# Linear attention on Trainium2: biases and an identity folded into products, gelu read from PSUM, work moved from VectorE to GpSimd and ScalarE

**Trace summary.** How to read it: one execution, slowest core, us unless ns; L and a number is a source line. 1 busy time by engine, 2 the same in 40 slices (tenths; PEclk the granted TensorE clock), 3 DMA queues, 4 the chain that set the end, 5 groups by cost and what they waited for, 6 DMA issues and landing times. The chain is left out here.

```text
span 3347.8 us, 47605 instructions
## 1 busy us (share of the span) xinstructions
PE 2826.6 (84%) x16804; PEld 1845.9 (55%) x16836; DVE 2471.8 (74%) x5355; ACT 1355.8 (40%) x2077; POOL 1443.6 (43%) x1584
## 2 busy tenths in 40 slices
PE   5888888769999999999956787534999999999992
PEld 2544544424444444444423555422889999999982
DVE  4888888768888888888717988757675666666663
ACT  2444444326666666666634444200221212222123
POOL 0223333312433432443338888613455555555434
PEclk8999999869999999999977777655999999999996
DMA  2222223274544454544211222221343343333226
GB/s 86 101 101 101 101 101 113 85 152 86 97 87 89 86 101 78 99 99 69 53 61 62 75 79 88 65 66 55 57 70 58 58 72 70 60 61 69 47 33 213
DMA packets 205407, 276.62 MB, mean 83 GB/s; under 512 B 39441, under 2 KB 162834, under 8 KB 201746
## 3 DMA queue, kind: packets, MB, share of 16 engines
q1 hardware_dynamic: 174450, 230.96, 26.7%
q0 software_dynamic: 30720, 42.62, 8.5%
HBM read 164.11 MB, written 109.40 MB: 82 GB/s over the span
## 5 line engine op out<-in xcount | busy, mean ns | idle before, releaser
L990 ACT ACTIVATE b_pt<-b_s 128x1024 f32<-128x1024 f32 (+3 forms) x768 | 603.7, 811 | 345.7 <-PE b_s L938 270.9
L1016 DVE TENSOR_REDUCE b_cmax<-b_ring 128x1 f32<-128x512 f32 (+2 forms) x704 | 464.6, 686 | 73.4 <-PE b_ring L895 54.1
L2200 ACT ACTIVATE e_hid<-e_h 128x512 f32<-128x512 f32 x320 | 192.0, 600 | 755.4 <-PE e_h L2158 722.4
L895 PE MATMUL b_ring<-b_aug_k,b_aug_q 108*128 108x512 bf16 (+3 forms) x1536 | 453.4, 336 | 44.1 <-DMA b_aug_k<-d_split 24.6
L2117 POOL DMA_INDIRECT d_rows_all<-e_out,e_row x160 | 264.8, 1655 | 287.1 <-DVE e_out L2262 250.5
L938 PE MATMUL b_s<-b_aug_q,b_aug_k 111*128 111x512 bf16 (+3 forms) x1280 | 382.1, 317 | 1.1 <-ACT b_pt L990 0.9
L2172 PE MATMUL e_o<-e_w_high,e_hid_high 128*128 128x256 f32 x1280 | 362.0, 283 | 0.0
L2172 PE MATMUL e_o<-e_w_low,e_hid_high 128*128 128x256 f32 x1280 | 361.6, 283 | 0.0
L2172 PE MATMUL e_o<-e_w_high,e_hid_low 128*128 128x256 f32 x1280 | 358.9, 280 | 0.0
L1124 POOL TENSOR_SCALAR_AFFINE_SELECT b_pt<-b_pt 128x512 f32<-128x512 f32 x256 | 162.6, 635 | 436.0 <-ACT b_pt L990 436.0
L1013 DVE CUSTOM_DVE_ANT_0 b_ring<-b_ring,b_mask_f 128x384 f32<-128x384 f32 (+1 forms) x512 | 314.7, 636 | 31.3 <-PE b_ring L895 25.4
(11 more groups left out here) (241 smaller groups left out, 5637.4 us busy)
## 6 DMA issues: line engine op xcount, KB each, us to landing
d_split<-a_parts SPq DMA_DIRECT2D x64, 384.0 KB, 2.6
b_aug_q<-d_split SPq DMA_DIRECT2D x192, 128.0 KB, 4.3
b_aug_k<-d_split SPq DMA_DIRECT2D x192, 128.0 KB, 6.9
d_v<-a_vs SPq DMA_DIRECT2D x8, 2048.0 KB, 6.3
b_v<-d_v SPq DMA_DIRECT2D x16, 1024.0 KB, 10.6
e_w_full<-in_w SPq DMA_DIRECT2D x16, 1024.0 KB, 5.5
a_xt<-in_xT SPq DMA_DIRECT2D x8, 1024.0 KB, 7.1
a_xs<-in_x SPq DMA_DIRECT2D x8, 1024.0 KB, 5.4
```

What stands on the lines that cost most here:

```text
L895: mm = pe.matmul(own, q[0:SCORE_ROWS, hd, t * P:t * P + P], k[0:SCORE_ROWS, hd, 512 * kc:512 * kc + n_keys], start=n_keys > P, stop=not di ...
L990: act.activation(pt[:, k % 3, 2 * pair:2 * pair + 2, 0:n], s_bank[pair][:, :, 0:n], ACT.Exp).then_inc(exp_done.sem, 1)
L1016: dve.tensor_reduce(cmax[:, g, h0:h0 + heads, t, kc], by_head, AX.X, ALU.max).then_inc(ring_read.sem, 1)
L2200: act.activation(hid[:, n % HID, :], h_bank[n % H_BANKS][:, :], ACT.Gelu).then_inc(gelu_done.sem, 1)
```

**Old kernel.**

| what | value |
|---|---|
| time, median of 3 (lowest to highest) | 3351.97 us (3346.87 to 3353.29) |
| time of the profiled execution | 3349.64 us |
| span of the profiled execution | 3347.8 us |
| mean granted clock of TensorE | 0.903 of full |
| PE, DVE, ACT, POOL busy, whole span | 84%, 74%, 40%, 43% |
| output projections of two turns that are three apart begin at | 394.36 and 629.79 us: 78.5 us a turn |
| first product of this function | 37.2 us |
| last store of the split parts issued | 689.8 us |

**Reference program.**

```python
query = x @ Wq + bq; keyp = x @ Wk + bk; value = x @ Wv + bv      # (8, 1024, 256)
Q, K = elu(query) + 1, elu(keyp) + 1
KV, Ksum = sum(K * value, axis=1), sum(K, axis=1)
Z = 1.0 / (Q * Ksum[:, None, :] + 1e-06)
out = (Q * KV[:, None, :] * Z) @ Wo + bo
x1 = layernorm(x + gelu(out))
y = real(ifft(fft(x1) @ w_freq))                                   # = x1 @ M, M real, 256 x 256
x2 = layernorm(x1 + y + bias)
k, q, v = split(x2 @ W_kqv, 3)                                     # for the third layer
```

**Change tried.**

- The biases `bo` and `bias` are no longer added by VectorE and GpSimd. Before the first turn VectorE splits each bias row into three bf16 rows, laid at partitions 0, 32 and 64 of a tile that is zero elsewhere; in every output projection and every product with M, TensorE first multiplies a bf16 tile of ones by it into the whole bank.
- The identity is added to M once, so x1 @ (M + I) holds the second residual. `x1b`, `h2` and the second residual addition are gone; moments and the second normalisation read `m_bank` in PSUM.
- Gelu reads `o_bank` directly; `pre` is gone.
- The first residual is added by GpSimd, and the cast of the middle bf16 part is made by GpSimd.
- Both normalisations are made by ScalarE (Identity with scale and bias), with the bias -mean * rstd made by GpSimd in two more small steps.
- `parts` and `rest` have four buffers in place of two.

```diff
     ORDER = {
         "tensor": ("project_out", "front", "times_m", "turn_x1", "turn_x2", "project_next"),
-        "scalar": ("front", "copy_x1", "gelu", "copy_x2", "next_parts"),
-        "vector": ("front_k", "norm_x1", "norm_x2", "front_q", "residual_1", "residual_2", "next_rests", "add_bias"),
-        "pool": ("x1_and_bias", "rstd_1", "rstd_2", "next_lows"),
+        "scalar": ("front", "norm_x1", "norm_x2", "gelu", "copy_x1", "copy_x2", "next_parts"),
+        "vector": ("front_k", "stats_1", "front_q", "stats_2", "next_rests"),
+        "pool": ("residual_1", "rstd_2", "rstd_1", "next_lows"),
     }
...
-        parts = sb("parts", [P, 2, 3, 512], BF16)
-        rest = sb("rest", [P, 2, 512])
+        parts = sb("parts", [P, 4, 3, 512], BF16)
+        rest = sb("rest", [P, 4, 512])
...
             pe.wait_ge(consts.sem, 12 * 16)
+            pe.wait_ge(consts_set.sem, consts_set.at(0))
...
-                        pe.wait_ge(o_added.sem, o_added.at(i, p - 1))
+                        pe.wait_ge(gelu_done.sem, gelu_done.at(i, p - 1))
+                        pe.matmul(o_bank[:, :], ones_b[:, :], bias_rows["o"][:, :], start=True, stop=False)
...
-                        pe.wait_ge(h2_done.sem, h2_done.at(i, p - 1))
+                        if i or p:
+                            pe.wait_ge(x2_done.sem, x2_done.at(i, p - 1))
+                        pe.matmul(m_bank[:, :], ones_b[:, :], bias_rows["m"][:, :], start=True, stop=False)
...
                 def gelu(s):
...
-                        act.wait_ge(o_added.sem, o_added.at(i, p))
+                        act.wait_ge(o_ready.sem, o_ready.at(i, p))
...
-                        act.activation(g[:, p % 2], pre[:, p % 2], ACT.Gelu_apprx_tanh).then_inc(gelu_done.sem, 1)
+                        act.activation(g[:, p % 2].rearrange("p t d -> p (t d)"), o_bank[:, :],
+                                       ACT.Gelu_apprx_tanh).then_inc(gelu_done.sem, 1)
...
+                        act.wait_ge(shift_done[1].sem, shift_done[1].at(i, p))
...
+                            ins = act.activation(x2s[:, t, :], m_bank[:, (t % 2) * D:(t % 2) * D + D], ACT.Identity,
+                                                 bias=shift[:, 1, t:t + 1], scale=rstd[:, 1, t:t + 1])
+                        ins.then_inc(x2_done.sem, 1)
...
+            for k in range(DC):
+                dve.tensor_tensor(w["m"][:, k, k * P:k * P + P], w["m"][:, k, k * P:k * P + P], eye[:], ALU.add)
+
+
+            for k, full in (("o", bo_b), ("m", bias_b)):
+                full = full[:].rearrange("p t d -> p (t d)")
+                for part in range(3):
+                    dve.drain()
+                    dve.tensor_copy(bias_part[:, part], full)
+                    dve.drain()
+                    dve.tensor_copy(bias_rows[k][32 * part:32 * part + 1, :],
+                                    bias_part[32 * part:32 * part + 1, part])
+                    if part < 2:
+                        dve.tensor_tensor(bias_rest[:, part], full, bias_part[:, part], ALU.subtract)
+                        full = bias_rest[:, part]
+            dve.drain()
+            dve.sem_inc(consts_set.sem, 1)
...
-                        dve.drain()
-                        dve.tensor_copy(parts[:, n % 2, 1, :], rest[:, n % 2, :]).then_inc(middle_done.sem, 1)
...
+                pool.tensor_scalar(var[:, which, c], mv[:, which, c, 1], EPS, None, ALU.add).then_inc(step.sem, 1)
+                pool.tensor_scalar(minus_mean[:, which, c], mv[:, which, c, 0], -1.0, None, ALU.mult)
+                pool.wait_ge(step.sem, step.at(i, 2 * p))
+                pool.tensor_tensor(rstd[:, which, c], var[:, which, c], neg_half[:, :], ALU.pow).then_inc(step.sem, 1)
+                pool.wait_ge(step.sem, step.at(i, 2 * p + 1))
+                pool.tensor_tensor(shift[:, which, c], minus_mean[:, which, c], rstd[:, which, c], ALU.mult).then_inc(
+                    shift_done[which].sem, 1)
...
+                        pool.tensor_tensor(h[:, hp, :], g[:, p % 2], xs[:, hp, :], ALU.add).then_inc(h_done.sem, 1)
...
+                        pool.wait_ge(rest_done.sem, rest_done.at(i, n))
+                        pool.tensor_copy(parts[:, n % 4, 1, :], rest[:, n % 4, :])
+                        pool.drain()
+                        pool.tensor_tensor(parts[:, n % 4, 2, :], rest[:, n % 4, :], parts[:, n % 4, 1, :],
                                            ALU.subtract).then_inc(split_done.sem, 1)
```

More of the change, by code:

```diff
@@ L176, in linear_attention_and_spectral @@
         vp = sb("vp", [P, DC, S])
-        pre = sb("pre", [P, 2, 2, D])
+        ones_b = sb("ones_b", [P, P], BF16)
+        bias_part = sb("bias_part", [P, 3, 2 * D], BF16)
+        bias_rest = sb("bias_rest", [P, 2, 2 * D])
+        bias_rows = {k: sb("bias_rows_" + k, [P, 2 * D], BF16) for k in "om"}
         g = sb("g", [P, 2, 2, D])
@@ L180, in linear_attention_and_spectral @@
         x1 = sb("x1", [P, NT, D])
-        x1b = sb("x1b", [P, NT, D])
-        h2 = sb("h2", [P, NT, D])
         x2s = sb("x2s", [P, NT, D])
@@ L187, in linear_attention_and_spectral @@
         rstd = sb("rstd", [P, 2, NT])
+        minus_mean = sb("minus_mean", [P, 2, NT])
+        shift = sb("shift", [P, 2, NT])
         x1t = sb("x1t", [P, 2, DC, 2 * P])
         x2t = sb("x2t", [P, DC, S])
-        parts = sb("parts", [P, 2, 3, 512], BF16)
-        rest = sb("rest", [P, 2, 512])
+        parts = sb("parts", [P, 4, 3, 512], BF16)
+        rest = sb("rest", [P, 4, 512])
         vs = sb("vs", [P, 2, NT, HH, VW])
@@ L206, in linear_attention_and_spectral @@
         o_ready = sig("o_ready", NPAIR)
-        o_added = sig("o_added", NPAIR, 1)
+        consts_set = sig("consts_set", 1)
         gelu_done = sig("gelu_done", NPAIR, 2)
@@ L210, in linear_attention_and_spectral @@
         mv_done = [sig(f"mv_done{k}", NPAIR) for k in range(2)]
-        eps_added = [sig(f"eps_added{k}", NPAIR) for k in range(2)]
-        rstd_done = [sig(f"rstd_done{k}", NPAIR) for k in range(2)]
+        rstd_step = [sig(f"rstd_step{k}", 2 * NPAIR) for k in range(2)]
+        shift_done = [sig(f"shift_done{k}", NPAIR) for k in range(2)]
         x1_done = sig("x1_done", NPAIR)
-        x1b_done = sig("x1b_done", NPAIR)
         turned = sig("turned", 2 * NPAIR)
@@ L217, in linear_attention_and_spectral @@
         m_ready = sig("m_ready", NPAIR, 2)
-        h2_done = sig("h2_done", NPAIR, 1)
         x2_done = sig("x2_done", NPAIR)
@@ L222, in linear_attention_and_spectral @@
         rest_done = sig("rest_done", 8)
-        middle_done = sig("middle_done", 8)
         v_copied = sig("v_copied", 4)
-        split_done = sig("split_done", 8, 2)
-        split_out = [sig(f"split_out{k}", 4, 1, 16) for k in range(2)]
+        split_done = sig("split_done", 8, 4)
+        split_out = [sig(f"split_out{k}", 2, 1, 16) for k in range(4)]
         v_set = sig("v_set", 1)
@@ L263, in _ @@
             sp.sem_inc(v_out.sem, v_out.start)
-            for k in range(2):
+            for k in range(4):
                 sp.sem_inc(split_out[k].sem, split_out[k].start)
@@ L293, in turn @@
                     sp.dma_start(split[bass.ds((i * 2 + half) * 2 + kind, 1), :, :, c * 512:c * 512 + 512].rearrange(
-                        "o r p s -> p (o r) s"), parts[:, n % 2]).then_inc(split_out[n % 2].sem, 16)
+                        "o r p s -> p (o r) s"), parts[:, n % 4]).then_inc(split_out[n % 4].sem, 16)
                 sp.wait_ge(v_copied.sem, v_copied.at(i, 3))
@@ L302, in _ @@
             sp.wait_ge(v_out.sem, v_out.at(N - 1))
-            for k in range(2):
-                sp.wait_ge(split_out[k].sem, split_out[k].at(N - 1, 3))
+            for k in range(4):
+                sp.wait_ge(split_out[k].sem, split_out[k].at(N - 1, 1))
         @block.tensor
@@ L347, in project_out @@
                                 mm = pe.matmul(o_bank[:, (t % 2) * D:(t % 2) * D + D], vp[:, k, t * P:t * P + P],
-                                               w["o"][:, k, :], start=(k == 0), stop=(k == DC - 1))
+                                               w["o"][:, k, :], start=False, stop=(t % 2 == 1 and k == DC - 1))
                         mm.then_inc(o_ready.sem, 1)
@@ L363, in times_m @@
                                                x1t[:, p % 2, k, (t % 2) * P:(t % 2) * P + P], w["m"][:, k, :],
-                                               start=(k == 0), stop=(k == DC - 1))
+                                               start=False, stop=(t % 2 == 1 and k == DC - 1))
                         mm.then_inc(m_ready.sem, 1)
@@ L447, in gelu, with norm_x1, norm_x2 @@
                         p = s
-                        act.wait_ge(o_added.sem, o_added.at(i, p))
+                        act.wait_ge(o_ready.sem, o_ready.at(i, p))
                         act.wait_ge(h_done.sem, h_done.at(i, p - 2))
-                        act.activation(g[:, p % 2], pre[:, p % 2], ACT.Gelu_apprx_tanh).then_inc(gelu_done.sem, 1)
```

(81 more changed lines are left out.)

**Outcome.** The edit cost 4.4% of the run time.

The changed kernel takes 3500.63 us (median of 4, 3498.8 to 3504.41) against 3352.63 us before in the same runs: a ratio of 1.0442, 95% interval 1.0419 to 1.0464. It is 148 us slower; 3320 was predicted.

A forecast was written before the change was run, and what follows sets the result against it. The prediction took VectorE's queue, felt as 14 us of TensorE waiting a turn, as the bound. Turns of 64.5 + 2.5 + 6 = 73 us save 38 over seven, preparation loses 7: 3352 - 38 + 7 = 3321, predicted 3320 us, range 3288 to 3350.

The forecast's parts named there:

- What bounds a turn before: First part, 78.5 us turns: no engine full; VectorE's queue bounds a turn, felt as 14 us of waiting on TensorE.
- VectorE unloaded by 21 us a turn, to about 45: First part: normalisations, casts, bias and residual additions leave VectorE, some 150 us in all, 21 a turn.
- I let 6 of the 14 us of waiting stay.: TensorE's waiting per turn: 6 of 14 us remains for reciprocals, GpSimd chains and the longer-held second bank; turn becomes 73 us.
- The hold of the second bank: Bank of the product with M, held until ScalarE has normalised; part of the 6 us of waiting left per turn.
- the unfavourable case: Chain round one bank, with GpSimd's slow casts, makes each turn 1 us longer: 3366 us; slower by over 0.2% had chance 0.10.
- the sum: Whole kernel: 3352 - 38 over seven turns + 7 for preparation = 3321 us.
- Bias products at 2.5 us a turn: TensorE, each turn: eight added bf16 products of 512 columns, at most 0.32 us each, add 2.5 us.
- Preparation, 7 us: Before TensorE's first product: bias rows' six casts, four subtractions and small copies lose 7 us.
- The last turn gains nothing: Last turn, without next-sequence work beside it: shorter queues but a longer hold of the bank, no gain.
- The strongest way to the other side: Product, moments, four GpSimd steps, ScalarE normalisation close round one bank; with slow casts, 1 us more per turn: 3366 us.

**Why the prediction was wrong.**

The main cause of the 148 us is this: the change made ScalarE the engine that frees both PSUM banks of the function (that of the output projection and that of the product with M), and put the freeing instructions, the gelu and the normalisation of x2, behind the next sequence's relus, exponential and table loads (the "front") in ScalarE's fixed order, so that TensorE waits in most slots for work on which the bank doesn't depend. With the gelu and both normalisations ahead of the front, and nothing else altered, the changed kernel takes 3357.7 instead of 3500.6 us. The reverse also holds: the kernel of before, its output projection made to wait for the gelu instead of VectorE's bias addition, takes 3432.8 instead of 3352.7 us with no work added.

Point by point:

- **What bounds a turn before.** It was said that no engine is full, that TensorE and VectorE wait for each other in program order, and that TensorE idles 14 us a turn, mostly on VectorE. The trace bears out the waiting: 12.7 us in a stretch of one turn. What was missed follows from the same reading: if waits and not work set the turn, the new waits had to be traced as carefully as the removed work.
- **VectorE unloaded by 21 us a turn, to about 45.** Right: 65.2 to 47.0 us. But it brought no gain in the changed kernel, and with ScalarE's better order still none (3357.7 against 3352.7 us); only with the bank of M freed early as well did it.
- **"I let 6 of the 14 us of waiting stay."** This is the step that failed. Idle time is 27.2 us a turn in the trace of after. Two mechanisms stand in its place. The first was not seen at all: the output projection now waits for the gelu of the pair before, 64.8 us in the whole part, and moving the gelu alone ahead of the front gives back 70 us. The diff showed it: the wait's name changed from the bias addition to the gelu, and `"front"` is first in ScalarE's order. In the timeline of after, two relus, an exponential and two table loads of 1.28 us stand between the key product and the gelu, and TensorE stood still for 5.3 us.
- **The hold of the second bank.** This is the second mechanism. The prediction named it, a chain of product, moments, four GpSimd steps and a normalisation on ScalarE round one bank, and priced it in the unfavourable case at 1 us a turn. It was mis-sized: in the changed kernel TensorE waits 87.7 us for this bank, 11 us a turn, and still 61.8 us, 7.7 a turn, with the gelu and both normalisations ahead of the front. With a copy by VectorE that frees the bank early the wait is 2.2 us and the kernel takes 3308.8 us, 49 us less. The length of the chain is not all of it. In the kernel with the better order the normalisation of x2 begins 2.6 us after its inputs are ready for two pairs in each turn, as x1's stands ahead of it: up to some 41 of those 61.8 us. The share of each is open.
- **Slower products behind the waits**, left out of the sum. Output projections and products with M, the same in number, took 83.2 + 92.6 us in place of 65.6 + 61.9, 48 us more; the projections for the third layer took 15 us less. After a 5.3 us standstill (499.38 to 502.90 us) the granted clock was 0.54 of full, near the lower of TensorE's two levels (1.2 of 2.4 GHz), and eight products took 3.30 us; in the stretch before the standstill (490.45 to 494.10 us) it was 1.00, and eight such products took 1.89 us.
- **Bias products at 2.5 us a turn.** Busy time was 15.9 + 15.2 us, 3.9 a turn: at full clock one took 0.38 us and not 0.32, and behind a standstill about 0.6. Leaving them out of the kernel with the better ScalarE order changed its time by 0.9 us only. The sum had put them on the path at full price; while the bank wait lasts they aren't.
- **Preparation, 7 us.** The first product starts 6.6 us later: right.
- **The last turn gains nothing.** From its first output projection to the next stage's first load it took 74.8 us (779.33 to 854.16) instead of 69.5 (629.79 to 699.33). It lost 5 us that the forecast didn't have.
- **The strongest way to the other side** was placed on the chain round the bank of M with GpSimd's slow casts, at 3366 us. The direction and the bank were right, and the size and the casts were not: in the lines view no product waits for GpSimd, and the larger part of the loss is ScalarE's order.

The moved work can be a gain. With the better order on ScalarE and the bank freed early the kernel takes 3308.8 us, 44 us under before. That this is near the 3320 that were forecast bears out nothing: it is another kernel, with another order and one copy more for each pair.

The Trainium skill, "Perfetto Trace Analysis", section "Matmuls", advises that independent products rotate through PSUM banks, so that emptying one overlaps the next one's products. No run here gives these products a second bank. What the runs show is the price of one that is emptied late, 61.8 us of waiting, against 2.2 us when a copy empties it early.

**What to carry to other kernels.**

When a change lets another engine empty a PSUM bank, or empties it later, write down for that bank: which instruction frees it, and what stands ahead of this instruction on its engine in the same slot, table loads and waits for unrelated products included. Here the freeing instructions belonged ahead of work that was less urgent, which was worth 143 us, and a bank that is alone was better freed by a copy of 0.7 us than held through moments, GpSimd and a normalisation, which was worth 49 us. Look also among the entries that were moved ahead for one that waits for another engine and stands before the one that frees the bank; what that is worth wasn't tried here. Work taken from a busy engine is only worth what the waits that remain allow. A wait can be tested alone, by putting it into the old kernel.

**What the runs showed of the hardware.**

- A standstill can cost TensorE more than itself. Behind one of 5.3 us the granted clock was 0.54 over 3.5 us, and eight products of 256 columns took 3.30 in place of 1.89 us. It was 0.54 again from 512.80 to 516.50 us, behind 4.6 us in which TensorE worked for 0.66 us. Behind a standstill of 2.34 us (ending at 490.23 us) it was 1.00, and the eight took 1.89 us. The mean of one product with M was 385 and 392 ns in the kernel before and the one with the early copy, with 2.5 and 2.2 us of waiting before these products; it was 464 ns with 61.8 us (the better order alone) and 527 ns with 87.7 us (the changed kernel).
- A change of ScalarE's function from the exponential to gelu took 1.28 us for the load; the gelu began 1.31 us after the exponential's end (497.33 to 498.64 us). The Trainium skill, "ScalarE: Activation LUTs", section "What ACT_TABLE_LOAD costs", has about 1283 ns for the load, and the trace agrees. The section adds a drain of about 1380 ns to every switch, and here the trace doesn't show it: between the two instructions there is the load and 0.03 us. The loads ahead of gelu number 22 both before and after; what changed is that in the changed kernel they stand in the path of the bank.
